# Feed-forward stage: norm vectors and scaled output in PSUM, two results in one bank, a factor by scalar operand

### Which function is being tuned?

```python
x = x + tanh(g_xattn[0]) * align(ctx_1024, layernorm(x))        # time-warping alignment, B=8, T=256, D=256
x = x + tanh(g_ffn[0]) * ffn(layernorm(x), ln1_g, ln1_b, w1, b1, ln2_g, ln2_b, w2, b2)
x = x + tanh(g_xattn[1]) * attention(layernorm(x), ctx_1024, ...)
x = x + tanh(g_ffn[1]) * experts(layernorm(x), ...)             # 8 experts, top 2

def act_quant_fake(x):
    scale = 127.0 / jnp.clip(jnp.max(jnp.abs(x), axis=-1, keepdims=True), 1e-05)
    return jnp.clip(jnp.round(x * scale), -128.0, 127.0) / scale

def bitlinear(x, w, b):                      # weight_quant_fake(w): ternary weights times one scale
    return jnp.einsum('btd,hd->bth', act_quant_fake(x), weight_quant_fake(w)) + b

def ffn(x, ...):                             # the stage that is changed: D=256, hidden 1024
    h = layernorm(x, ln1_g, ln1_b)
    h = gelu(bitlinear(h, w1, b1))
    h = layernorm(h, ln2_g, ln2_b)
    return bitlinear(h, w2, b2)
```

### What does the change do?

Two vectors of the first norm (g1 and c1) are copied to PSUM bank 0 at the start, and the two steps that use them read them there. The scaled output (out1) moves from SBUF to a PSUM bank of the hidden layer that belongs to the other parity of tiles. The aligned rows move from bank 0 to the second half of bank 7, whose first half holds the second layer's output. The weight factor is multiplied in as the scalar operand of a tensor-scalar instruction instead of a tensor-tensor one. Three waits of TensorE are added for the shared banks.

```diff
--- before.py
+++ after.py
@@ -851,7 +851,7 @@
         return [arena.take(parts, cols, dtype) for _ in range(2)]
     h, hq, hqT = pair(D), pair(D, BF16), arena.take(P, D, BF16)
     z, w, zq, zqT = pair(HID), pair(HID), pair(HID, BF16), arena.take(P, HID, BF16)
-    out1 = arena.take(P, D)
+    g1_ps, c1_ps = m.bank(0)[:, 0, 0:D], m.bank(0)[:, 0, D:2 * D]
     mask = m.late.take(S, TQ)
     half_mask = m.late.take(S, TQ)
     junk = m.late.take(P, HID, BF16)
@@ -867,7 +867,7 @@
 
 
 
-    names = ("start mhalf mask E x1 st1 mv1 v1 r1 t1 h am1 inv1 sc1 f1 hr hq T1 hqT Z z g neg2 sq2 v2 r2 "
+    names = ("start vectors mhalf mask E x1 st1 mv1 v1 r1 t1 h am1 inv1 sc1 f1 hr hq T1 hqT Z z g neg2 sq2 v2 r2 "
              "t2 n2 h2 am2 inv2 sc2 f2 zr zq T2 zqT Y y x2").split()
     q = {n: sem(n) for n in names}
 
@@ -981,7 +981,8 @@
                 b = t // 2 if isinstance(t, int) else (t - p) // 2
                 wait(q["mask"], (t // 2 if isinstance(t, int) else b) + 1)
                 wait(q["x1"], t)
-                pe.matmul(m.bank(0)[:, 0, 0:D], mask[:, p * P:(p + 1) * P],
+                wait(q["y"], t - 6)
+                pe.matmul(m.bank(7)[:, 0, D:2 * D], mask[:, p * P:(p + 1) * P],
                           m.ctx[:, bass.ds(b, 1), :].rearrange("s b d -> s (b d)"), start=True, stop=True)\
                   .then_inc(q["E"], 1)
 
@@ -996,6 +997,7 @@
             def up(t, p):
                 wait(q["hqT"], t + 1)
                 wait(q["z"], t - 1)
+                wait(q["x2"], t - 4)
                 for n in range(2):
                     for k in range(KD):
                         mm = pe.matmul(m.bank(2 + 2 * p + n)[:, 0, :], hqT[:, k * P:(k + 1) * P],
@@ -1013,6 +1015,7 @@
             def down(t, p):
                 wait(q["zqT"], t + 1)
                 wait(q["y"], t)
+                wait(q["x1"], cap(t + 7))
                 for k in range(HT):
                     mm = pe.matmul(m.bank(7)[:, 0, 0:D], zqT[:, k * P:(k + 1) * P],
                                    m.w2T[:, k, :], start=(k == 0), stop=(k == HT - 1))
@@ -1024,6 +1027,9 @@
         def _(dve):
             wait = Waits(dve, sem("tick_dve"))
             dve.wait_ge(m.ld_ffn, 96)
+            dve.tensor_copy(g1_ps, g1).then_inc(q["vectors"], 1)
+            dve.tensor_copy(c1_ps, c1).then_inc(q["vectors"], 1)
+            dve.wait_ge(q["vectors"], 2)
 
             def path_mask(b):
 
@@ -1041,7 +1047,7 @@
 
             def add_aligned(t, p):
                 wait(q["E"], t + 1)
-                dve.scalar_tensor_tensor(work(t), m.bank(0)[:, 0, 0:D], m.tanh[:, 0:1], work(t),
+                dve.scalar_tensor_tensor(work(t), m.bank(7)[:, 0, D:2 * D], m.tanh[:, 0:1], work(t),
                                          ALU.mult, ALU.add).then_inc(q["x1"], 1)
 
             def stats1(t, p):
@@ -1065,18 +1071,18 @@
             def factors(t, p, k, inv, sc, f, wscale):
                 wait(q["inv" + k], t + 1)
                 dve.reciprocal(sc[p], inv[p]).then_inc(q["sc" + k], 1)
-                dve.tensor_tensor(f[p], inv[p], wscale, ALU.mult).then_inc(q["f" + k], 1)
+                dve.tensor_scalar(f[p], inv[p], wscale, None, ALU.mult).then_inc(q["f" + k], 1)
 
             def center1(t, p):
                 wait(q["r1"], t + 1)
                 wait(q["hq"], t - 1)
                 wait(q["z"], t - 1)
-                dve.scalar_tensor_tensor(h[p], work(t), mv1[p][:, 0:1], g1, ALU.subtract, ALU.mult)\
+                dve.scalar_tensor_tensor(h[p], work(t), mv1[p][:, 0:1], g1_ps, ALU.subtract, ALU.mult)\
                    .then_inc(q["t1"], 1)
 
             def affine1(t, p):
                 wait(q["t1"], t + 1)
-                dve.scalar_tensor_tensor(h[p], h[p], r1[p], c1, ALU.mult, ALU.add).then_inc(q["h"], 1)
+                dve.scalar_tensor_tensor(h[p], h[p], r1[p], c1_ps, ALU.mult, ALU.add).then_inc(q["h"], 1)
 
             def largest1(t, p):
                 wait(q["h"], t + 1)
@@ -1116,16 +1122,20 @@
             def factors2(t, p):
                 factors(t, p, "2", inv2, sc2, f2, m.wscale[:, 1:2])
 
+            def out1(p):
+
+                return m.bank(4 - 2 * p)[:, 0, 0:D]
+
             def add_out(t, p):
                 wait(q["Y"], t + 1)
                 wait(q["f2"], t + 1)
                 wait(q["x2"], t)
-                dve.scalar_tensor_tensor(out1, m.bank(7)[:, 0, 0:D], f2[p], b2,
+                dve.scalar_tensor_tensor(out1(p), m.bank(7)[:, 0, 0:D], f2[p], b2,
                                          ALU.mult, ALU.add).then_inc(q["y"], 1)
 
             def add_x2(t, p):
                 wait(q["y"], t + 1)
-                dve.scalar_tensor_tensor(work(t), out1, m.tanh[:, 2:3], work(t), ALU.mult, ALU.add)\
+                dve.scalar_tensor_tensor(work(t), out1(p), m.tanh[:, 2:3], work(t), ALU.mult, ALU.add)\
                    .then_inc(q["x2"], 1)
 
             path_mask(0)
```

### Where does the old version spend its time?

The page is one execution under the profiler, slowest core; times in us unless marked ns, Lnnn a source line. Parts: engine busy times, 40 slices in busy tenths (PEclk is TensorE's granted clock), DMA queues, the critical chain, the costliest instruction groups (busy, mean ns, idle before and its releaser), DMA issues. The chain is left out here.

```text
span 930.8 us, 14696 instructions
## 1 busy us (share of the span) xinstructions
PE 701.5 (75%) x4182; PEld 569.8 (61%) x4183; DVE 571.6 (61%) x1541; ACT 301.0 (32%) x521; POOL 312.6 (34%) x442
## 2 busy tenths in 40 slices
PE   4435778455546444999999999229999999999993
PEld 2223344212322222788888888128999999999992
DVE  1369989599999876777777764643334333343331
ACT  4466455366676651333333333000000000000000
POOL 3310000166676643222122110132444444444431
PEclk9775979556565557999999999658999999999997
DMA  6041320500000001000000000765666666566744
GB/s 217 16 115 27 51 36 2 203 0 1 0 0 0 1 0 48 1 24 24 18 18 23 24 18 24 235 231 164 189 172 172 181 190 188 171 175 184 203 117 107
DMA packets 62844, 83.01 MB, mean 89 GB/s; under 512 B 25945, under 2 KB 49705, under 8 KB 62601
## 3 DMA queue, kind: packets, MB, share of 16 engines
q1 hardware_dynamic: 53193, 66.52, 22.6%
q0 software_dynamic: 8448, 13.91, 7.5%
q10 hardware_dynamic: 1152, 1.97, 0.6%
HBM read 71.03 MB, written 13.46 MB: 91 GB/s over the span
## 5 line engine op out<-in xcount | busy, mean ns | idle before, releaser
L1897 PEld LDWEIGHTS banks<-arena,early 128*128 128x128 f32 x1248 | 147.5, 194 | 4.4 <-issue 2.5
L1897 PE MATMUL banks<-arena,early 128*128 128x128 f32 x1248 | 147.9, 277 | 1.9 <-DVE arena L1931 1.3
L1909 PE MATMUL banks<-late,arena 128*128 x624 | 141.2, 379 | 0.8 <-DVE arena L1939 0.8
L1909 PEld LDWEIGHTS banks<-late,arena 128*128 128x128 f32 x624 | 115.5, 190 | 15.3 <-issue 1.2
L1931 DVE TENSOR_TENSOR arena<-banks,arena 128x1024 f32<-128x1024 f32 x39 | 47.8, 1225 | 114.1 <-PE banks L1897 114.1
L1871 ACT ACTIVATE arena<-banks 128x256 f32<-128x256 f32 x39 | 15.0, 384 | 291.1 <-PE banks L1887 291.1
L1859 POOL DMA_INDIRECT sum_dram<-arena x39 | 62.1, 1591 | 27.9 <-POOL arena L1857 27.9
L1939 DVE TENSOR_TENSOR arena<-banks,keep 128x256 f32<-128x256 f32 x39 | 16.6, 425 | 70.0 <-PE banks L1909 70.0
L1850 POOL DMA_INDIRECT arena<-y_dram,arena x39 | 49.2, 1261 | 27.8 <-POOL arena L1848 27.8
L634 PE MATMUL banks<-late,arena 128*77 128x384 f32 x128 | 47.3, 527 | 10.2 <-ACT arena L476 10.2
L1361 PE MATMUL banks<-late,arena 128*128 128x384 f32 x128 | 47.2, 514 | 1.2 <-DVE arena L1499 0.6
(11 more groups left out here) (293 smaller groups left out, 1441.4 us busy)
## 6 DMA issues: line engine op xcount, KB each, us to landing
early<-in_L_ffn_W_dram SPq DMA_DIRECT2D x39, 1024.0 KB, 6.3
late<-in_L_ffn_W_dram SPq DMA_DIRECT2D x8, 1024.0 KB, 11.9
sum_dram<-keep SPq DMA_DIRECT2D x17, 128.0 KB
keep<-in_x_dram SPq DMA_DIRECT2D x4, 512.0 KB, 9.8
arena<-in_L_ffn_w_dram POOLq DMA_DIRECT2D x2, 1024.0 KB, 7.0
y_dram<-keep SPq DMA_DIRECT2D x16, 128.0 KB, 1.7
out_dram<-sum_dram SPq DMA_DIRECT2D x4, 512.0 KB, 5.9
keep<-in_L_ffn_b_dram SPq DMA_DIRECT2D x1, 1024.0 KB, 4.7
```

What stands on the lines that cost most here:

```text
L1897: mm = pe.matmul(h_ps[:, j, :], w1[p][:, k, j * P:(j + 1) * P], xT[:, k * P:(k + 1) * P], start=(k == 0), stop=(k == KD - 1))
L1909: mm = pe.matmul(m.bank(5)[:, 0, 0:D], hT[p][:, k * P:(k + 1) * P], w2[:, bass.ds(of[2], 1), k, :].rearrange("p e d -> p (e d)"), start=(k ...
```

### How long did it take before?

| | |
|---|---|
| time, median of 3 runs | 932.07 us (931.24 to 933.59) |
| profiled execution: its own time, its span | 932.61 us, 930.8 us |
| busy, share of the span: PE, DVE, ACT, POOL | 75%, 61%, 32%, 34% |
| 260 to 300 us (feed-forward), of 40 us: PE, DVE, ACT, POOL busy | 21.49, 37.99, 27.87, 27.93 |
| 300 to 340 us (feed-forward), of 40 us: PE, DVE, ACT, POOL busy | 17.58, 36.05, 26.15, 28.48 |
| 400 to 425 us (attention), of 25 us: PE, DVE, ACT, POOL busy | 25.00, 19.73, 9.25, 5.32 |
| DVE, first and last add of the feed-forward's output (L1128) | 214.7 and 349.0 us |

### Faster or slower?

Faster: a run takes 1.5% less time than it did.

| | before | after |
|---|---|---|
| time, median | 931.79 us (931.24 to 933.59, 4 runs) | 917.99 us (916.32 to 919.56, 4 runs) |
| profiled execution: time, span | 932.61, 930.8 us | 916.32, 914.5 us |
| ratio | 1 | 0.9848 (95% interval 0.9826 to 0.987) |
| DVE busy over the span | 571.6 us | 548.6 us |

The kernel is 13.8 us faster; the forecast was 921 us. First the groups on DVE after, over the stretch of the feed-forward, with the columns of the earlier trace rows. L1138 is the final add (L1128 before), L1085 and L1080 the first norm's shift and centering (L1079, L1074), L1133 the scaling of the output (L1123), L1111 the second norm's centering (L1105).

A forecast was written before the change was run, and what follows sets the result against it. GpSimd's in-order chain, with the squares, was taken to bound the middle rounds: 12.5 us saved over about eleven rounds, about 1 us lost to copies, 11.5 us less in sum, so 921 us, range 911 to 929.

The forecast's parts named there:

- Stall, not work: VectorE's final add (1636 ns) and first norm's shift (1019 ns) are partly stall; an operand in PSUM brings about 478 ns.
- What bounds the round: Middle feed-forward rounds: GpSimd's in-order chain limits the fall; without its 0.67 us wait for VectorE a round is 8.67 us.
- 38 us of VectorE's time given back: Feed-forward: faster add, shift, centering and factor save VectorE some 2.4 us per tile, 38 us over 16 tiles.
- Which part: VectorE's savings per tile: final add 1.16 us, first norm's shift 0.54 us, a little less again for centering and factor.
- In the last rounds nothing is gained.: Last feed-forward rounds: VectorE already waits for the second layer, so nothing is gained there.
- About eleven rounds at 1.1 us, 12.5 us: Feed-forward rounds having products and new tiles together: about eleven, each about 1.1 us shorter, 12.5 us in all.
- About 1 us for the two copies: Kernel start: the two copies cost about 1 us, at 478 ns or so each.
- The strongest way to a slower end: TensorE's aligned product waits for the previous round's scaled output; 1 us in each of 22 rounds gives 943 us; slower 0.06.

### Why was the prediction right, and where it missed?

The main cause: in the kernel before, VectorE's steps with both operands in SBUF (the final add of the output, then the first norm's centering and shift) fell into GpSimd's 128x1024 products. They ended only after the product did, the first norm's aggregate came after them, and GpSimd, which takes its steps in order, then waited for it. GpSimd's waits there fell from 27.0 us (15 times) to 15.8 us (5 times) with the change, and the eight middle rounds of the feed-forward (a round lasts from one sum of squares on ScalarE to the next) from 9.90 to 8.61 us. With the two norm vectors alone in PSUM the kernel took 921.21 us, 11.5 us less than before; with these two steps alone put back to SBUF it took 928.74 us, 10.75 us more than the changed kernel.

Which step stalled changed from round to round. Before the change, one round and the next (L1128 is the final add, L1074 the centering, L1079 the shift, L899 the step of GpSimd that needs the aggregate):

```profile
258.41 2.41 POOL L921 TENSOR_TENSOR arena<-arena 128x1024 f32<-128x1024 f32 x1
...
258.87 2.23 DVE L1079 SCALAR_TENSOR_TENSOR arena<-arena 128x256 f32<-128x256 f32 x1
...
265.94 2.02 DVE L1128 SCALAR_TENSOR_TENSOR keep<-arena,keep 128x256 f32 x1
...
269.46 0.99 DVE L1074 SCALAR_TENSOR_TENSOR arena<-keep,arena 128x256 f32<-128x256 f32 x1
...
270.71 0.46 DVE L1079 SCALAR_TENSOR_TENSOR arena<-arena 128x256 f32<-128x256 f32 x1
...
271.63 0.19 POOL L899 TENSOR_SCALAR arena<-arena 128x1 f32<-128x1 f32 x1 [1.46 <-DVE arena L1055]
```

In three of the eight middle rounds the shift stalled and GpSimd waited 0.67 us each time. In the other five the final add stalled for 2.0 to 2.3 us, the shift not at all, and GpSimd's waits were 1.2 to 3.5 us, together 8.8 of the 10.8 us.

- **Stall, not work.** The prediction took the slow instructions for stalled ones that come down to about 478 ns with an operand in PSUM. They came down to 465 to 484 ns. The Trainium skill says the same on its page "SBUF — State Buffer", section "Who interferes with whom": a VectorE instruction with two SBUF inputs contends with a GpSimd instruction that reads SBUF, and one with at most one SBUF input, outside the two-port modes, does not. The traces agree: the shift took 2.23 us behind a product, and 0.47 us during one with its vector in PSUM. The hold goes the other way too: GpSimd's tiny L899, which after the change runs behind VectorE's long second-norm centering (L1111), has a median of 512 ns after and 191 before.
- **What bounds the round.** It was forecast that a round could fall only to the loop of GpSimd and ScalarE, 9.34 - 0.67 = 8.67 us. Measured: 8.67 us in the round from 252.94 to 261.61 us, 8.61 on average, and in the eight middle rounds GpSimd no longer waits for VectorE. With half of the second norm's shift left out on GpSimd the kernel took 902.14 us, 15.9 us less, as a kernel bound by that loop does; VectorE's busy time fell by 12 us in that run as well, so it doesn't show this alone.
- **38 us of VectorE's time given back.** The four moved steps gave back just that: 37.5 us (final add 18.5, shift 8.9, centering 6.2, factor 3.9). But as a gain of VectorE the step was too large: its busy time fell by 23 us, because other steps stalled in their place. The second norm's centering has its input and output in SBUF, and went from 992 to 1684 ns, since VectorE now reaches it while a product still runs. The step behind it needs that same product anyhow: the reduction after it now idles 6.5 us in all for GpSimd, and none before the change.
- **Which part.** The prediction named the final add first, with the largest saving (1.16 us per tile). Taken alone it is worth little: with the scaled output alone put back in SBUF the kernel took 920.53 us, 2.5 us more than the changed kernel, and the whole change without the two norm vectors gained only 3.7 us. The second figure has its reason in the trace: with the add out of the way the centering stalled in its place, 2.17 us where it had been 0.99, still in front of the aggregate. The shift, 0.54 us per tile, and the centering are the last stalls in front of the aggregate, and taking both away brought 11.5 us. The size of a stall didn't tell its worth.
- **"In the last rounds nothing is gained."** This step failed. It was read from VectorE's idle 0.87 us before the scaling of the output in one of these rounds. The last three rounds fell from 8.79 to 7.60 us, 3.6 us in all, of which 2.9 us come from one of them (309.22 to 319.70 us before, 7.60 us after). The stalls there lay ahead of the hidden layer's step, on which gelu, the mean and GpSimd hang. Before:

```profile
312.30 1.53 DVE L1068 TENSOR_TENSOR arena<-arena,keep 128x1 f32<-128x1 f32 x1
313.75 0.47 DVE L1123 SCALAR_TENSOR_TENSOR arena<-banks,arena 128x256 f32<-128x256 f32 x1
314.26 2.26 DVE L1128 SCALAR_TENSOR_TENSOR keep<-arena,keep 128x256 f32<-128x256 f32 x1
316.44 1.27 DVE L1097 SCALAR_TENSOR_TENSOR arena<-banks,arena 128x1024 f32<-128x1024 f32 x1
```

```profile
317.74 1.06 ACT L949 ACTIVATE arena<-arena 128x1024 f32<-128x1024 f32 x1 [2.64 <-DVE arena L1097]
```

```profile
318.98 0.23 POOL L907 TENSOR_SCALAR arena<-arena 128x1 f32<-128x1 f32 x1 [2.75 <-ACT arena L949]
```

  The factor (L1068) and the final add (L1128) each stall, the hidden step (L1097) comes late, gelu (L949) waits 2.64 us for it and GpSimd's mean (L907) 2.75 us for gelu. After the change the same mean starts with no wait, at the end of the product, at 294.20 and at 301.80 us:

```profile
299.47 2.35 POOL L921 TENSOR_TENSOR arena<-arena 128x1024 f32<-128x1024 f32 x1
301.80 0.66 POOL L907 TENSOR_SCALAR arena<-arena 128x1 f32<-128x1 f32 x1
```

  Which part of the change did this isn't separated: with the two norm steps put back to SBUF the last three rounds took 7.63 us each, with the vectors alone in PSUM 7.75.

- **About eleven rounds at 1.1 us, 12.5 us.** In its place the runs show 10.3 us in eight middle rounds of 1.29 us, 3.6 in the last three and 1.9 in the rounds ahead of the middle ones. The sum of 11.5 us was 2.3 us too small against 13.8. That it came so near is in part luck: the middle rounds gave less than the 12.5 us, and the last rounds, put at nothing, and the first ones made up for it.
- **About 1 us for the two copies.** Not seen. VectorE was idle for 5.93 us before the first mask; after, it was idle for 5.07 us and copied for 0.8: it waits there for data anyhow.
- **The strongest way to a slower end,** TensorE's wait for the scaled output, did occur, 12.6 us in 9 waits, but nothing hung on it: VectorE's own wait for the aligned rows stayed at 3.3 us (3 times), as before. With the banks and waits alone the kernel took 932.00 us against 932.45.

What the traces leave open: the stretch from the last final add to the end of the span was 1.8 us longer after the change (583.6 against 581.8 us), and the stages ahead of the feed-forward ended 1.7 us earlier, with the same instructions. The 1.7 us say nothing of the change: over the eight kernels traced here those stages ended anywhere between 166.6 and 169.3 us. Of the 1.8 us, 1.0 has passed by the attention's first query statistics; the rest stays open.

### What carries over to other kernels?

When two engines stall each other, first look for the instruction behind the stalled one that a third step waits for; the stalls in front of it are those to take away, by moving one operand to another memory or by putting that instruction ahead of the stalled one (6.6 us came from the order alone here, where the stalls got shorter too). Take away all of them: with the final add freed and the norm steps left, the next step stalled in its place and only 3.7 us came. Then work out the loop that is left, since it says how far a round can fall, and count every round in which the loop runs, the first and the last ones too. An engine that idles somewhere in a round is no proof that its stalls elsewhere in that round are free.

### What did the hardware show that was not expected?

A GpSimd instruction and a VectorE instruction of one element per partition can be held for a whole large instruction of the other engine. The factor, 128x1 of two SBUF tensors, took 627 ns on average with the vectors alone in PSUM, against 195 ns as a tensor-scalar instruction; one of them, issued 0.42 us into a product of 2.35 us, took 1.94 us and ended with it. The first step of GpSimd's deviation, 128x1 as well, had a median of 704 ns there, against 191 before the change.

Writing the scaled output to PSUM instead of SBUF cost VectorE nearly nothing: 485 against 478 ns for 128x256.

The attention's first matmuls ran at a lower granted clock after the change. Windows of the kernel before, then after, at the same distance from the last final add (us, busy us and counts, granted clock, DMA share, GB/s):

```profile
355.00:361.00 6.00, 4.39 (x10) 2.42 (x11) 2.44 (x6) 0.38 (x1) 2.02 (x4) 0.59 0.27 109
361.00:367.00 6.00, 2.68 (x15) 1.73 (x14) 4.66 (x9) 1.48 (x3) 1.95 (x4) 1.00 0.00 0
```

```profile
337.00:343.00 6.00, 4.47 (x8) 2.48 (x9) 2.36 (x6) 0.38 (x1) 1.97 (x4) 0.50 0.28 115
343.00:349.00 6.00, 2.68 (x11) 1.77 (x10) 4.40 (x9) 0.38 (x1) 1.27 (x4) 0.78 0.01 3
```

In both, TensorE had been without work for 6 us at 0.50 (1.2 GHz) before these windows; before the change the full 2.4 GHz was there in the second of them, after it only on part of it. The first query statistics then came 13.5 us behind the last final add, against 12.5. This isn't one execution's chance alone: with only the banks and waits changed the two windows read 0.55 and 1.00 (12.7 us), and in all five other kernels 0.50 and 0.78 (13.5 to 13.9 us). What sets it is not shown.
